# A two-layer graph kernel: the first row tile in plain fp32, x in one load, and part of a projection in split float32r

**Profile.** One profiled execution on the slowest core, in us unless ns is written; L12 is line 12 of the kernel. 1 busy time (PEld: TensorE's weight loads), 2 busy tenths in 40 slices (PEclk: granted clock), 3 DMA queues, 4 the chain that ended last, 5 costly groups with the idle time before them and its releaser, 6 DMA issues.

```text
span 81.1 us, 1546 instructions; the slowest of 8 cores (80.1 to 81.1 us)
## 1 busy us (share of the span) xinstructions
PE 71.4 (88%) x560; PEld 55.6 (69%) x560; DVE 52.6 (65%) x153; ACT 29.1 (36%) x70; POOL 33.5 (41%) x57
## 2 busy tenths in 40 slices
PE   4999999148999999979999999999999999999600
PEld 3677787105778877548686868866868888889500
DVE  0031245997487997789979682815322999697870
ACT  6136756690010922648471514232512111111110
POOL 5000006799999999999987902020000000000000
PEclk9999999965569999999999999999999999999985
DMA  1897999998898000000000000000000000080202
GB/s 20 282 188 222 344 372 370 284 109 217 333 408 325 24 0 0 0 12 4 0 0 0 4 0 8 0 0 0 0 0 0 0 8 0 0 259 34 95 34 96
DMA packets 3031, 8.22 MB, mean 101 GB/s; under 512 B 336, under 2 KB 592, under 8 KB 3024
## 3 DMA queue, kind: packets, MB, share of 16 engines
q1 hardware_dynamic: 3024, 8.13, 32.5%
HBM read 7.08 MB, written 1.05 MB: 100 GB/s over the span
## 4 chain that ended last, share of the span: by engine, by line
PE 59%; POOL 19%; issue 12%; DVE 5%; ACT 1%; POOLq 0%; DVEq 0%
POOL adj_h L189 6%; PE agg_ps L293 5%; PE agg_ps L294 5%; PE agg_ps L295 5%; POOL y_h L185 5%; PE agg_ps L339 4%; PE agg_ps L276 4%; PE agg_ps L271 4%; PE uz_ps L329 4%; PE uz_ps L334 4%; PE uz_ps L330 4%; PE uz_ps L225 4%; PE agg_ps L265 3%; POOL up L193 3%; POOL x_up L196 3%
## 5 line engine op out<-in xcount | busy, mean ns | idle before, releaser
L434 ACT ACTIVATE std<-moments,eps 128x1 f32<-128x1 f32 x16 | 4.7, 295 | 29.4 <-DVE moments L533 29.4
L265 PE MATMUL agg_ps<-y_h,adj_h 128*128 128x257 f16 x64 | 9.9, 295 | 3.2 <-POOL adj_h L189 1.8
L511 DVE SCALAR_TENSOR_TENSOR adj_l<-adj_in,scale,adj_h 128x1024 f16<-128x1024 f32 x8 | 10.6, 1326 | 3.0 <-POOL adj_h L189 3.0
L294 PE MATMUL agg_ps<-z_l,adj_h 128*128 128x256 f16 x40 | 10.9, 273 | 0.0
L293 PE MATMUL agg_ps<-z_h,adj_h 128*128 128x256 f16 x40 | 10.9, 273 | 0.0
L295 PE MATMUL agg_ps<-z_h,adj_l 128*128 128x256 f16 x40 | 10.9, 273 | 0.0
L196 POOL TENSOR_SCALAR x_up<-x_in,up 128x256 f32<-128x256 f32 x8 | 9.8, 1228 | 1.3 <-POOL up L193 1.3
L189 POOL TENSOR_SCALAR adj_h<-adj_in,scale 128x1024 f16<-128x1024 f32 x8 | 9.0, 1119 | 1.3 <-DVE scale L497 1.3
L276 PE MATMUL agg_ps<-y_h,adj_l 128*128 128x257 f16 x64 | 9.3, 292 | 0.0
L415 ACT ACTIVATE adj_l<-adj_in 128x1024 bf16<-128x1024 f32 x8 | 8.4, 1049 | 2.4 <-DMA adj_in<-adjt 2.3
L265 PEld LDWEIGHTS agg_ps<-y_h,adj_h 128*128 128x128 f16 x64 | 5.8, 103 | 5.0 <-POOL y_h L185 2.2
(11 more groups left out here) (105 smaller groups left out, 142.7 us busy)
## 6 DMA issues: line engine op xcount, KB each, us to landing
adj_in<-adjt SPq DMA_DIRECT2D x8, 512.0 KB, 12.8
xt_in<-xt SPq DMA_DIRECT2D x4, 256.0 KB, 5.2
x_in<-x SPq DMA_DIRECT2D x2, 256.0 KB, 11.0
w_in<-w SPq DMA_DIRECT2D x1, 512.0 KB, 10.5
x_in<-x SPq DMA_DIRECT2D x1, 512.0 KB, 16.5
out<-res SPq DMA_DIRECT2D x1, 512.0 KB, 3.2
k_in<-k SPq DMA_DIRECT2D x1, 256.0 KB, 3.4
out<-res SPq DMA_DIRECT2D x1, 256.0 KB, 2.5
```

What stands on the lines that cost most here:

```text
L265: nc.tensor.matmul(agg_ps[i % 3][:, 0:F + 1], adj_block(adj_h, i, k), y_h[:, k, 0:F + 1], start=(k == 0), stop=False)
L294: nc.tensor.matmul(bank[:, 0:F], adj_block(adj_h, i, k), z_l[:, k], start=False, stop=False)
L511: nc.vector.scalar_tensor_tensor(adj_l[:, i], adj_in[:, i], col(scale, OF_ADJ[i]), adj_h[:, i], ALU.mult, ALU.subtract).then_inc(adjl_read ...
```

**Starting point.**

| | before |
|---|---|
| median of 3 runs | 84.29 us (83.52 to 85.05) |
| the profiled execution | 82.89 us |
| its span, slowest core | 81.1 us |
| TensorE busy | 71.4 us (88%) |
| VectorE busy | 52.6 us (65%) |
| GpSimd busy | 33.5 us (41%) |
| ScalarE busy | 29.1 us (36%) |
| DMA, mean over the span | 101 GB/s |

**Computes.**

```python
# x (8, 1024, 256), adj (8, 1024, 1024), kernel K (256, 256), W (256, 512), all fp32
def layer0(x, adj, K):
    out = relu((adj @ x) @ K)
    mask = (sum(x != 0, axis=-1, keepdims=True) > 0)
    return out * mask

def layer1(x, adj, W):
    deg = sum(adj, axis=-1, keepdims=True)
    agg = (adj @ x) / maximum(deg, 1e-6)
    return relu(concat([x, agg], axis=2) @ W.T)

x = layernorm(x + layer0(x, adj, K))
x = layernorm(x + layer1(x, adj, W))
```

**Patch.** Tile 0 of the first layer is aggregated by eight plain fp32 matmuls of adj_in and y, without scale or split, on a y that is stored with a column of ones for the degree. adj_h and adj_l of tile 0 are still made, last of all tiles, for the second layer. The fourth piece of y is made as three float32r products of xt and K, each split into a rounded part and a rest (GpSimd and VectorE split xt, ScalarE and VectorE split K). x is one load behind a4 instead of three; the rows of x for tiles 0 and 1 come from fp32 transposes of xt on TensorE. y_high and the scaling of x move from GpSimd to ScalarE. Each column of the scales gets its own sum, TensorE's opening warm-up has 20 matmuls instead of 16, and the order of the work in the queues is adapted.

```diff
-    WARM_UPS = 16
+    WARM_UPS = 20
...
+        SPLIT = 3
+        k_r, k_rest = sb("k_r", [P, FT, F], fp32r), sb("k_rest", [P, FT, F], fp32r)
+        xt_r, xt_rest = sb("xt_r", [P, PIECES - SPLIT, FT, PER * P], fp32r), sb("xt_rest", [P, PIECES - SPLIT, FT, PER * P], fp32r)
...
-        y = sb("y", [P, T, F])
+        y, rel0 = sb("y", [P, T, F + 2]), sb("rel0", [P, F])
...
-            load_adj(0)
-            load_adj(1)
-            load_x(0)
-            load_adj(2)
+            for i in range(4):
+                load_adj(i)
...
             sp.dma_start(w_in[:], w1).then_inc(w_loaded, 16)
-            load_adj(3)
-            load_x(1)
             load_adj(4)
-            load_adj(5)
-            load_x(2)
-            load_adj(6)
-            load_adj(7)
+            sp.dma_start(x_in[:], x).then_inc(x_loaded, 16)
+            for i in range(5, T):
+                load_adj(i)
...
-            def y_high(p):
-                pool.wait_ge(ys_ready, 1)
-                pool.wait_ge(yf_ready[p], 1)
-                nc.gpsimd.tensor_scalar(y_h[:, pair(p), 0:F], y[:, pair(p)], y_s[:], 1.0, ALU.mult, ALU.mult).then_inc(yh_ready, 1)
...
-                nc.gpsimd.tensor_scalar(adj_h[:, i], adj_in[:, i], col(scale, OF_ADJ[i]), 1.0, ALU.mult, ALU.mult).then_inc(adjh_ready, 1)
-
-            def x_scaled(i):
-
-                nc.gpsimd.tensor_scalar(col(up, i), col(scale, OF_ADJ[i]), y_s[:], 1.0, ALU.mult, ALU.mult).then_inc(up_ready, 1)
-                pool.wait_ge(x_loaded[X_PART_OF[i]], 16)
-                pool.wait_ge(up_ready, i + 1)
-                nc.gpsimd.tensor_scalar(x_up[:, i], x_in[:, i], col(up, i), 1.0, ALU.mult, ALU.mult).then_inc(xup_ready, 1)
+                nc.gpsimd.tensor_scalar(adj_h[:, i], adj_in[:, i], col(scale, i), 1.0, ALU.mult, ALU.mult).then_inc(adjh_ready, 1)
+
+            def units(i):
+
+                nc.gpsimd.tensor_scalar(col(up, i), col(scale, i), y_s[:], 1.0, ALU.mult, ALU.mult).then_inc(up_ready, 1)
+                pool.wait_ge(up_ready, i)
                 nc.gpsimd.tensor_scalar(col(eps0, i), col(up, i), col(up, i), LN_EPS / X1_UP ** 2, ALU.mult, ALU.mult).then_inc(eps0_ready, 1)
...
+            for q in range(PIECES - SPLIT):
+                pool.wait_ge(xt_loaded[SPLIT + q], 16)
+                nc.gpsimd.tensor_scalar(xt_r[:, q], xt_in[:, SPLIT + q], 1.0, 1.0, ALU.mult, ALU.mult).then_inc(xr_ready, 1)
+
+            pool.wait_ge(ys_ready, 1)
+            adj_high(1)
+            units(1)
+            adj_high(2)
+            units(2)
+            adj_high(3)
+            norm0(0)
+            units(3)
+            norm0(1)
+            adj_high(4)
+            units(4)
+            norm0(2)
+            for i in range(5, T):
+                adj_high(i)
+                units(i)
+                norm0(i - 2)
             adj_high(0)
-            y_high(2)
-            y_high(3)
-            x_scaled(0)
-            adj_high(1)
-            x_scaled(1)
-            for i in range(2, T):
-                adj_high(i)
-                x_scaled(i)
-                norm0(i - 2)
             norm0(T - 2)
...
+            def project_y_split(p):
+                q = p - SPLIT
+                pe.wait_ge(xr_ready, q + 1)
+                if q == 0:
+                    pe.wait_ge(kr_ready, 1)
+                    pe.wait_ge(krest_ready, 1)
+                for t in range(PER):
+                    at = slice(t * P, (t + 1) * P)
+                    for k in range(FT):
+                        nc.tensor.matmul(y_pair(p)[:, t], xt_r[:, q, k, at], k_r[:, k], start=(k == 0), stop=False)
+                    for k in range(FT):
+                        nc.tensor.matmul(y_pair(p)[:, t], xt_r[:, q, k, at], k_rest[:, k], start=False, stop=False)
+                    if t == 0:
+                        pe.wait_ge(xrest_ready, q + 1)
+                    for k in range(FT):
+                        last = nc.tensor.matmul(y_pair(p)[:, t], xt_rest[:, q, k, at], k_r[:, k], start=False, stop=(k == FT - 1))
+                last.then_inc(y_done, 1)
...
+            def aggregate_plain(first, end):
+
                 if first == 0:
-                    pe.wait_ge(adjh_ready, i + 1)
-                    if i == 2:
-                        pe.wait_ge(masked_ready, 1)
-                    if i >= 3:
-                        pe.wait_ge(pre0_ready, i - 2)
-                        pe.wait_ge(deg_kept_ready, i - 2)
+                    pe.wait_ge(adj_loaded[0], 16)
                 for k in range(first, end):
-                    if i == 0 and k % PER == 0:
+                    if k % PER == 0:
+                        pe.wait_ge(yf_ready[k // PER], 1)
+                    last = nc.tensor.matmul(agg_ps[0][:, 0:F + 1], adj_block(adj_in, 0, k), y[:, k, 0:F + 1], start=(k == 0), stop=(k == T - 1))
+                if end == T:
+                    last.then_inc(agg0_done, 1)
...
+            def transpose_x(i):
+
+                pe.wait_ge(yl_ready, 3 + i)
+                for k in range(FT):
+                    last = nc.tensor.transpose(tr_ps[i][:, k * P:(k + 1) * P], xt_in[:, i // PER, k, i % PER * P:(i % PER + 1) * P], ident[:])
+                last.then_inc(xtr_done, 1)
...
-            project_y(3)
+            project_y_split(3)
             for i in range(T):
                 sum_rows(i)
-            sum_magnitudes(0)
-
-            high_y_high(0, 0, PER)
-            sum_magnitudes(1)
-            high_y_high(0, PER, T)
-            high_y_low(0)
-            low_y_high(0)
-            sum_magnitudes(2)
+
+            aggregate_plain(0, 4)
+            sum_magnitudes(1, mag_ready[1])
+            aggregate_plain(4, T)
+            sum_magnitudes(2, mag_ready[2], before=1)
             high_y_high(1)
             high_y_low(1)
             low_y_high(1)
-            sum_magnitudes(WA3)
+            sum_magnitudes(3, mag_ready[3], before=2)
+            transpose_x(0)
+            transpose_x(1)
             high_y_high(2)
             high_y_low(2)
+            low_y_high(2)
+            sum_magnitudes(OF_W, w_mag_ready, before=3)
+            high_y_high(3)
             transpose_x1(0)
-            low_y_high(2)
-            for i in range(3, T):
-                if i + 1 < T:
-                    sum_magnitudes(i + 1)
+            high_y_low(3)
+            sum_magnitudes(4, mag_ready[4], before=OF_W)
+            low_y_high(3)
+            transpose_x1(1)
+            project_uz_high(0)
+            high_y_high(4)
+            sum_magnitudes(5, mag_ready[5], before=4)
+            project_uz_low(0)
+            project_uz(1)
+            high_y_low(4)
+            transpose_x1(2)
+            low_y_high(4)
+            for i in range(5, T):
+
+                c = (i + 1) % T
+                sum_magnitudes(c, mag_ready[c], before=i)
                 high_y_high(i)
                 project_uz(i - 3)
                 high_y_low(i)
...
+            def y_high(p):
+                if p == 0:
+                    act.wait_ge(ys_ready, 1)
+                act.wait_ge(yf_ready[p], 1)
+                nc.scalar.activation(y_h[:, pair(p), 0:F], y[:, pair(p), 0:F], ACT.Copy, scale=y_s[:]).then_inc(yh_ready, 1)
+
+            def relu_first():
+                act.wait_ge(kept0_ready, 1)
+                act.wait_ge(agg0_done, 1)
+                nc.scalar.activation(rel0[:], agg_ps[0][:, 0:F], ACT.Relu, scale=kept0[:]).then_inc(rel0_ready, 1)
+
+            def x_scaled(i):
+
+                act.wait_ge(up_ready, i)
+                if i == 1:
+                    act.wait_ge(xtr_done, 2)
+                else:
+                    act.wait_ge(x_loaded, 16)
+                source = tr_ps[1][:, 0:F] if i == 1 else x_in[:, i]
+                nc.scalar.activation(x_up[:, i], source, ACT.Copy, scale=col(up, i)).then_inc(xup_ready, 1)
...
+            act.wait_ge(k_loaded, 16)
+            nc.scalar.activation(k_r[:], k_in[:], ACT.Copy).then_inc(kr_ready, 1)
             abs_x(0)
             abs_x(1)
             keep_y(0)
             abs_x(2)
             abs_x(3)
-            abs_adj(0)
+            for p in range(PIECES - 1):
+                y_high(p)
             abs_adj(1)
+            y_high(PIECES - 1)
             abs_adj(2)
+            relu_first()
+            abs_adj(3)
             abs_w()
-            abs_adj(3)
+            x_scaled(1)
+            abs_adj(4)
             root(0, 0)
+            root(0, 1)
+            x_scaled(2)
+            x1t_high(0)
             w_high()
-            abs_adj(4)
-            x1t_high(0)
-            root(0, 1)
-            for i in range(3, T):
+            abs_adj(5)
+            x1t_high(1)
+            x_scaled(3)
+            root(0, 2)
+            take_z(0)
+            take_u(0)
+            for i in range(4, T):
...
+            def add_x_first():
+                dve.wait_ge(xtr_done, 1)
+                dve.wait_ge(rel0_ready, 1)
```

(146 more changed lines are left out.)

26 lines of the change are left out of this document (12 added, 14 removed).

**Predicted.** Bound by a supply chain, then a slow clock: 4.8 us gained at tile 1, 3.5 us left after the give-back, 4.8 with a smoother handover; 3.9 us taken, 84.29 - 3.9 = 80.4 us, range 78.3 to 83.0 us.

**Effect.** Change in run time: -7.2%.

| | before | after |
|---|---|---|
| median, same chip | 83.91 us | 77.77 us |
| ratio, 95% interval | | 0.9283 (0.9194 to 0.9372) |
| the profiled execution | 82.89 us | 77.64 us |
| its span, slowest core | 81.1 us | 75.8 us |
| TensorE busy | 71.4 us (88%) | 69.4 us (92%) |

The kernel is 6.1 us faster by the medians and 5.3 us by the spans of the two profiled executions.

A forecast was written before the change was run, and what follows sets the result against it.

The forecast's parts named there:

- What bounds the stretch: From y's projection to tile 1's end: GpSimd's adj_h supply chain, only two products before the next wait, then clock 0.51.
- Tile 0 in fp32, 3.9 us: First layer, tile 0: eight fp32 products of 0.49 us, needing no scale, adj_h or adj_l; TensorE busy, clock expected high.
- The float32r products, 1 to 2 us: Fourth piece of y: the twelve float32r products taken at 1 to 2 us, against 1.97 us before.
- feared price of 5.9 us: Strongest contrary case: twelve float32r products at fp32's 0.49 us, 3.9 us more; with 1.5 us of normalization waits, about 85.8 us.
- Tile 1 ends near 21.0 us, 4.8 us gained: First layer, tile 1: three products of about 1.0 us each, ending near 21.0 us instead of 25.86.
- Part is given back, down to 3.5 us: VectorE statistics and first normalization: project_uz(0) near 28.3 us, not 29.69; with 2.1 us of tile 3 done, 3.5 us left.
- From there nothing changes: After project_uz(0): TensorE nearly full in both kernels, second layer untouched, so the gain should reach the end.

**Why the prediction named the right way but too small a gain.**

The forecast was 80.4 us from 84.29 us, a gain of 3.9 us, with a range of 78.3 to 83.0 us; measured were 77.77 us against 83.91 us on the same chip.

The main cause of the gain is that TensorE no longer waits for the split of the first tiles, and so keeps its clock. adj_h of tile 1 is ready at 17.65 us instead of 21.44 us, because tile 0's adj_l no longer stands ahead of tile 1's scale at VectorE, nor tile 0's x_up and the later y_h ahead of tile 1's adj_h at GpSimd; and until then TensorE has fp32 matmuls of tile 0 that need none of it. In the kernel after with tile 0's split made first, going from fp32 to fp16 products for tile 0 raised the time from 78.5 to between 82.0 and 82.4 us. That left 0.8 us of the gain over before. With the queues of before, fp32 for tile 0 alone gained nothing (ratio 1.007, 1.004 to 1.010): TensorE stood idle for 2.86 us for adj_h of tile 1. Each half is worth little without the other.

Of the new supply, three pieces were put back one at a time: y_h and most of x_up on GpSimd cost 0.9 us, tile 0's split made first cost 0.8 us, and the fourth piece of y in fp32 cost 0.1 us. What y_l from PSUM, x in one load, the separate sums of the scales and the longer warm-up are worth was not measured.

Point by point:

- **What bounds the stretch.** The forecast said: a chain of supply, and then a slow clock. The chain is shown. (Of tile 0's products four, and not two, ran before the next wait.) The clock is no second cause in the kernel before: with its gaps filled by idle matmuls the clock stayed at 1.00, tile 2 started 1.3 us earlier, and nothing was gained at the end (ratio 1.005, 0.996 to 1.014), since x1 and x1t_l came hardly earlier. Once the supply is early the clock matters: with six of tile 0's eight matmuls left out of the kernel after, one core kept its clock and had a span of 74.7 us, another fell to 0.50 and had 77.9 us. With tile 0 in fp16 in the new queues, an estimated 2.1 us of the 3.8 us lost are the clock (cores that kept 1.00 against the slowest, each from the start of y's fourth piece).
- **Tile 0 in fp32, 3.9 us.** Right: it took from 14.15 to about 17.87 us, 3.7 us, and TensorE was granted 1.00 throughout, as was forecast. The Trainium skill, "FP8 and Floating Point Precision", TensorE Precision Notes, gives four passes through the array for true fp32; the trace agrees, with 3.7 / 8 = 0.46 us for a matmul against 0.9 / 8 = 0.11 us in fp16.
- **The float32r products, 1 to 2 us.** Right: 1.52 us. This term was a bare choice, with no row behind it. The feared price of 5.9 us did not come. With fp32 put back there the kernel took 77.89 us, so this part of the change gave 0.1 us by the medians and 0.3 us by the traces.
- **Tile 1 ends near 21.0 us, 4.8 us gained.** Nearly right: it ended at 20.56 us, 5.3 us gained, though tile 0 started at 14.15 and not at 13.8 us.
- **Part is given back, down to 3.5 us.** This is the step that failed. The forecast had the statistics of two tiles and adj_l of tile 3 at VectorE, and the first normalization, hold the first project_uz back to 28.3 us, so that 1.3 of 4.8 us were lost. This wait did not come. The statistics of both tiles, from 21.49 to 24.17 us, ran beneath the products of tiles 2 and 3; adj_l of tile 3 was ready at 25.44 us, 0.4 us before TensorE took it up; the transposes of x1 found their input ready; and project_uz started at 26.95 us with TensorE busy all the way: 2.74 us gained there, not 1.4 us. With the 2.1 us of tile 3's work done earlier that is 4.8 us. Only the 0.5 us from the end of tile 1 to the start of tile 2 were given back, mainly for the two transposes of x on TensorE, which the forecast did not count.
- **From there nothing changes.** Also too small, by 0.73 us. Between the first project_uz and the second layer, before took 50.85 - 29.69 = 21.16 us and after 45.28 - 26.95 = 18.33 us; 2.1 us of that is tile 3's work done earlier. The remaining 0.73 us are mostly waits that the old kernel had and the new one has not:

```profile
33.32 0.18 PE L248 MATMUL sum_ps<-mag,down 128*128 128x1 bf16 x1 [0.18 <-ACT adj_l L415]
...
34.93 0.39 PE L329 MATMUL uz_ps<-w_h,x1t_h 128*128 128x512 f16 x1 [0.45 <-DVE x1t_l L553]
```

These lines are of the kernel before. With most of x_up and y_h put back on GpSimd the kernel after took 78.63 us, 0.9 us more, and a wait for x1t_l came back at the same project_uz (0.59 us), with one of 0.15 us for adj_h ahead of it. So a GpSimd queue relieved of x_up was a reason to expect these waits to go.

So 2.74 + 2.1 + 0.73 = 5.57 us at the start of the second layer, and 5.3 us at the end of the spans. The medians say 6.1 us, because two of before's four times, 84.29 and 85.05 us, are well above the other two, 83.40 and 83.52 us. A later comparison shows what such times can be: in six of before's fifteen executions one or two cores had spans of 82.6 to 83.2 us where the others had about 81 us, and these took 84.5 to 85.0 us, against 82.9 to 83.4 us for seven others. Where such a core was profiled, in before with its gaps filled, it began y's fourth piece at 13.30 us and the others at 10.85 to 12.00 us, so its delay lies in the opening. None of after's four executions has one; whether its longer warm-up is the reason no run shows.

The range thus missed by 0.5 us, and both parts were needed: 5.3 us off the 84.29 us that the forecast started from would be 79.0 us, inside the range. The middle of the forecast, 3.9 us, is too small by either measure, and for that the give-back is the main reason.

**What to carry to other kernels.**

Where an engine waits for a prepared form of its first operand, let it work on the raw form first, even at four times the price per product, and defer the preparation that this saves; but reorder the preparing queues in the same step, since here the raw form alone gave nothing and the new queues alone about 0.8 us. Before giving something back in a forecast, look for the wait that would show it, and count the waits further on that a relieved queue takes away. A low clock in a profile is a loss only where the next input is already there: filling the gaps of the kernel before held the clock and gained nothing, while in the new queues the fallen clock cost 2 to 3 us.

**What the runs showed of the hardware.**

- GpSimd slows where VectorE reads two operands of SBUF. adj_h of a tile took 1.11 us alone and 2.00 us beside VectorE's adj_l; two y_h took 2.76 us beside adj_l and y_l in before, and four took 2.86 us where y_l reads y from PSUM instead; eps, one column, took 0.26 us and beside adj_l 1.12 us. The Trainium skill, "SBUF — State Buffer", Who interferes with whom, states that a VectorE instruction with two SBUF inputs contends with a GpSimd instruction that reads SBUF; these rows agree.
- float32r cost 1.52 / 12 = 0.13 us for a matmul of 128x256, near fp16's 0.11 us and far from fp32's 0.45 us (1.81 / 4).
- Nearly the same gaps bring the clock down on some cores and not on others, within one execution. With most of tile 0 left out, a core with waits of 0.90 and 0.77 us kept 1.00 (span 74.7 us), and one with waits of 0.89 and 0.75 us fell to 0.50 (77.9 us). With only tile 0 in fp32 in the queues of before, cores that stood idle for 2.85 us kept 1.00, and one that stood idle for 2.86 us was at 0.50.
